# Where three biases are added in an attention layer, and who transposes the first two tiles of P

**Trace summary.** The page is one execution under the profiler, slowest core; times in us unless marked ns, Lnnn a source line. Parts: engine busy times, 40 slices in busy tenths (PEclk is TensorE's granted clock), DMA queues, the critical chain, the costliest instruction groups (busy, mean ns, idle before and its releaser), DMA issues.

```text
span 354.1 us, 5693 instructions; the slowest of 8 cores (351.1 to 354.1 us)
## 1 busy us (share of the span) xinstructions
PE 313.7 (89%) x1872; PEld 158.3 (45%) x1872; DVE 164.9 (47%) x335; ACT 152.8 (43%) x261; POOL 72.1 (20%) x82
## 2 busy tenths in 40 slices
PE   0898899997999359799999999999999999998960
PEld 0646774443455124344444444444444444444420
DVE  4404312364299953406153447152343677654560
ACT  0404221221367072564534574535446655565450
POOL 7910000001067800000010312030301233300011
PEclk9999999999899959999999999999999999999996
DMA  5999999999259464311343343233330546532332
GB/s 129 214 194 257 167 162 158 186 184 150 44 91 165 72 100 81 59 25 67 61 148 61 106 118 111 54 120 59 120 60 25 154 151 148 121 62 86 89 122 118
DMA packets 53645, 40.76 MB, mean 115 GB/s; under 512 B 43224, under 2 KB 43248, under 8 KB 53616
## 3 DMA queue, kind: packets, MB, share of 16 engines
q0 software_dynamic: 11328, 29.89, 37.3%
q1 hardware_dynamic: 42288, 10.50, 17.2%
HBM read 34.09 MB, written 8.39 MB: 120 GB/s over the span
## 4 chain that ended last, share of the span: by engine, by line
PE 77%; DMA 7%; DVE 6%; issue 6%; ACT 1%; POOL 0%; DVEq 0%; ACTq 0%; POOLq 0%; SPq 0%
PE pb L268 21%; PE pb L353 16%; PE pb L298 14%; PE pb L331 13%; DMA pT<-pn 5%; PE pb L251 4%; PE pb L237 4%; DVE pn L606 3%; DMA row<-x 2%; PE pb L321 2%; PE pb L224 2%; PE pb L286 1%; DVE row L618 1%; DVE ssum L588 1%; DVE xfm L537 1%
## 5 line engine op out<-in xcount | busy, mean ns | idle before, releaser
L298 PE MATMUL pb<-wv_sb,xfm 128*128 128x512 bf16 x256 | 61.7, 397 | 0.0
L331 PE MATMUL pb<-wo_sb,ao 128*128 128x512 bf16 x256 | 58.0, 379 | 1.9 <-ACT ao L444 1.9
L353 PE MATMUL pb<-swt_sb,cT 128*128 128x512 bf16 x256 | 57.4, 379 | 1.9 <-ACT swt_sb L476 1.9
L268 PE MATMUL pb<-xfm,wk_sb 128*128 128x512 bf16 x256 | 56.7, 379 | 0.0
L772 POOL TENSOR_TENSOR row<-row,bo_bc 128x1024 f32<-128x1024 f32 x16 | 37.6, 2364 | 67.6 <-DVE bo_bc L563 67.4
L768 POOL DMA_DIRECT2D y<-row x16 | 8.8, 553 | 185.5 <-DVE row L648 185.5
L648 DVE TENSOR_SCALAR row<-row,nmz,rstd 128x1024 f32<-128x1024 f32 x16 | 13.0, 812 | 65.4 <-ACT rstd L472 65.1
L606 DVE TENSOR_TENSOR pn<-pexp,rden 64x512 bf16<-64x512 bf16 x32 | 39.7, 1242 | 0.9 <-DVE rden L594 0.3
L353 PEld LDWEIGHTS pb<-swt_sb,cT 128*128 128x128 bf16 x256 | 25.0, 98 | 32.0 <-issue 2.1
L298 PEld LDWEIGHTS pb<-wv_sb,xfm 128*128 128x128 bf16 x256 | 25.5, 102 | 29.5 <-issue 5.1
L268 PEld LDWEIGHTS pb<-xfm,wk_sb 128*128 128x128 bf16 x256 | 24.9, 98 | 29.6
(11 more groups left out here) (57 smaller groups left out, 288.4 us busy)
## 6 DMA issues: line engine op xcount, KB each, us to landing
row<-x POOLq DMA_DIRECT2D x16, 512.0 KB, 5.6
y<-row POOLq DMA_DIRECT2D x16, 512.0 KB, 3.0
wq_sb<-wq POOLq DMA_DIRECT2D x8, 256.0 KB, 13.1
wk_sb<-wk POOLq DMA_DIRECT2D x1, 2048.0 KB, 33.9
wv_sb<-wv POOLq DMA_DIRECT2D x1, 2048.0 KB, 46.0
wo_sb<-wo POOLq DMA_DIRECT2D x1, 2048.0 KB, 58.6
stg<-x POOLq DMA_DIRECT2D x8, 256.0 KB, 33.0
wst<-wf POOLq DMA_DIRECT2D x8, 256.0 KB, 35.2
```

Of the source, the lines that this page charges most:

```text
L268: mm = e.matmul(bank[:, :], wt[:, k * D + m * 128: k * D + (m + 1) * 128], xfm[g % 2][:, k * 512:(k + 1) * 512], start=(k == 0), stop=(k = ...
L298: mm = e.matmul(bank[:, :], xfm[g % 2][:, k * 512 + j * 128: k * 512 + (j + 1) * 128], wv[:, k * D + hf * 512: k * D + (hf + 1) * 512], st ...
L331: mm = e.matmul(bank[:, :], ao[t % 2][:, k * 128:(k + 1) * 128], wo[:, k * D + hf * 512: k * D + (hf + 1) * 512], start=(k == 0), stop=(k ...
L353: mm = e.matmul(bank[:, :], cT[t % NCT][:, k * 128:(k + 1) * 128], swt[:, k * D + hf * 512: k * D + (hf + 1) * 512], start=(k == 0), stop= ...
```

**Old kernel.**

| what | value |
|---|---|
| median of 3 runs | 354.48 us |
| the profiled execution: its time, the span of its slowest core (6) | 355.67 us, 354.1 us |
| TensorE busy | 313.7 us, 89% of the span |
| VectorE, ScalarE, GpSimd busy | 47%, 43%, 20% |
| 0 to 50.4 us | transposes of x, Q of the first 8 tiles |
| 50.4 to 90 us | K, the first scores, V(0), the bias row |
| 90 to 128 us (slots 0 to 2) | TensorE busy 26.90 of 38.00 us, granted clock 0.90 |
| 128 to 144 us | TensorE busy 14.45 of 16.00 us, granted clock 0.85 |
| 144 to 323.4 us | TensorE busy 179.00 of 179.40 us, granted clock 1.00 |
| one bias addition on GpSimd (L772), x16 | 2.364 us each; the first at 86.9 us |
| landing of Wk, of bo (from issue at 12.0 and 14.6 us) | 33.9 and 59.3 us later |

**Task.**

```python
# x: (8, 2048, 1024); 8 heads of dk = 128; blocks of 64 tokens
q = (x @ Wq + bq).reshape(B, nb, 64, H, dk)     # k and v alike, with bk and bv
scores = einsum('bnqhd,bnkhd->bhnqk', q, k) * dk ** -0.5
probs = softmax(scores)
out = einsum('bhnqk,bnkhd->bnqhd', probs, v).reshape(B, S, D)
x = layernorm(x + out @ Wo + bo)
x = layernorm(x + x @ sign(Wf).T)
```

**Patch.** bv is added where the attention output is evicted: ScalarE evicts the first four heads with bv's column as the activation's bias, one instruction per head, and VectorE the other four with one addition. bo alone is added to x by GpSimd; it is loaded right after Wk, and the first eight additions come before the slots, each after TensorE has transposed its tile. The additions for tiles 8 to 15 wait for P of the same tile. The bias row is gone. P of tiles 0 and 1 is transposed by TensorE and evicted by ScalarE. The four transposes of x ahead of Q1 stand together, with their evictions among those of Q.

```diff
+P_ON_PE = 2
...
     u += [("QK", n) for n in range(21, 24)]
-    u += [("V", 0), ("V", 1)]
-    u += [("B", 0), ("B", 1)]
+    u += [("P", 0)] + [("V", 0), ("V", 1)]
...
-            def bo_effective():
...
+            def p_transpose(t):
+                if t == 0:
+                    e.wait_ge(dve_idb, 1)
+                e.wait_ge(dve_pn, t + 1)
+                bank = take("P", t)[:, :].bitcast(BF16)
+                for h in range(H):
+                    mm = e.transpose(bank[:, h * 128:(h + 1) * 128],
+                                     pn[t % 2][:, h * 128:(h + 1) * 128], ident_bf[:, :])
+                mm.then_inc(pe_p, 1)
...
             def attn_out(t):
                 e.wait_ge(act_v, 2 * t + 2)
-                e.wait_ge(d_pT[t % 2], 16 * (t // 2 + 1))
+                if t < P_ON_PE:
+                    e.wait_ge(act_p, t + 1)
+                else:
+                    e.wait_ge(d_pT[t % 2], 16 * (t // 2))
...
             def out_proj(t):
-                e.wait_ge(act_ao, 2 * t + 2)
+                if t == 0:
+                    e.wait_ge(d_wo, 16)
+                e.wait_ge(act_ao, t + 1)
                 for hf in range(2):
                     bank = take("O", 2 * t + hf)
                     for k in range(KC):
+                        if hf == 0 and k == 4:
+                            e.wait_ge(dve_ao, t + 1)
...
+            for t in range(4, 8):
+                transpose_x(t)
             for half in range(2):
-                transpose_x(4 + 2 * half)
-                transpose_x(5 + 2 * half)
                 q1_half(half)
...
+            p_transpose(0)
             v(0)
-            bo_effective()
             for t in range(NT):
...
                     v(t + V_AHEAD)
+                if t == 0:
+                    p_transpose(1)
...
+            def p_evict(t):
+                e.wait_ge(pe_p, t + 1)
+                e.copy(pT[t % 2][:, :], bank_of("P", t)[:, :].bitcast(BF16)).then_inc(act_p, 1)
...
             def ao_evict(t):
                 if t >= 2:
                     e.wait_ge(pe_o, 2 * (t - 1))
-                for hf in range(2):
-                    e.wait_ge(pe_a, 2 * t + hf + 1)
-                    e.copy(ao[t % 2][:, hf * 512:(hf + 1) * 512],
-                           bank_of("A", 2 * t + hf)[:, :]).then_inc(act_ao, 1)
+                e.wait_ge(pe_a, 2 * t + 1)
+                for h in range(4):
+                    op = e.activation(ao[t % 2][:, h * 128:(h + 1) * 128],
+                                      bank_of("A", 2 * t)[:, h * 128:(h + 1) * 128], AF.Identity,
+                                      bias=bcol[:, 64 + h:65 + h], scale=1.0)
+                op.then_inc(act_ao, 1)
...
+            def ao_evict(t):
+                if t >= 2:
+                    e.wait_ge(pe_o, 2 * (t - 1))
+                e.wait_ge(pe_a, 2 * t + 2)
+                e.tensor_tensor(ao[t % 2][:, 512:1024].rearrange("p (h q) -> p h q", h=4),
+                                bank_of("A", 2 * t + 1)[:, :].rearrange("p (h q) -> p h q", h=4),
+                                bass.AP(bcol, 68, [[128, 128], [1, 4], [0, 128]]), ALU.add).then_inc(dve_ao, 1)
...
-            bo_effective()
             for t in range(NT):
+                ao_evict(t)
                 if t >= Y_BEHIND:
                     normalize(t - Y_BEHIND)
...
-            p_transpose(0)
-            p_transpose(1)
             x_transpose(8)
...
             def bias(t):
+                if t == 0:
+                    e.wait_ge(d_bo, 16)
                 e.wait_ge(d_x[t % NR], 16 * (t // NR + 1))
+                if t < NR:
+                    e.wait_ge(pe_t, 2 * t + 2)
+                else:
+                    e.wait_ge(dve_pn, t + 1)
                 e.tensor_tensor(row[t % NR][:, :], row[t % NR][:, :], bo_bc[:, :], ALU.add).then_inc(gp_bias, 1)
...
             w_load(wk, wk_h, d_wk)
+            e.dma_start(bo_bc[:, :], bass.AP(bo_t, 0, [[0, 128], [1, D]])).then_inc(d_bo, 16)
             w_load(wv, wv_h, d_wv)
             w_load(wo, wo_h, d_wo)
-            e.dma_start(bo_bc[:, :], bass.AP(bo_t, 0, [[0, 128], [1, D]])).then_inc(d_bo, 16)
...
-            e.wait_ge(dve_b, 2)
-            bias(0)
-            wf_stage(4)
...
-            bias(7)
-            x_stage(15)
+            for t in range(NR):
+                bias(t)
+            for i in range(NWS, KC):
+                wf_stage(i)
+            for t in range(12, 16):
+                x_stage(t)
             for t in range(NT):
                 store(t)
...
-                if 2 <= t and t - 2 + NR < NT:
-                    bias(t - 2 + NR)
+                if NR <= t + 6 < NT:
+                    bias(t + 6)
```

More of the change, by code:

```diff
@@ L60, in bank_order @@
     u += [("QK", n) for n in range(8)]
-    u += [("T", i) for i in range(8, 12)] + [("Q1", i) for i in range(4)]
-    u += [("T", i) for i in range(12, 16)] + [("Q1", i) for i in range(4, 8)]
+    u += [("T", i) for i in range(8, 16)]
+    u += [("Q1", i) for i in range(8)]
     u += [("QK", n) for n in range(8, 18)] + [("S", 0)] + [("QK", n) for n in range(18, 21)] + [("S", 1)]
     u += [("QK", n) for n in range(21, 24)]
-    u += [("V", 0), ("V", 1)]
-    u += [("B", 0), ("B", 1)]
+    u += [("P", 0)] + [("V", 0), ("V", 1)]
     for t in range(NT):
@@ L71, in bank_order @@
             u += [("V", 2 * (t + V_AHEAD)), ("V", 2 * (t + V_AHEAD) + 1)]
+        if t == 0:
+            u += [("P", 1)]
         u += [("QK", n) for n in first]
@@ L137, in build_program @@
         bcol = sb("bcol", [128, 128], F32)
-        bvr = r1c[0]
         bo_bc = sb("bo_bc", [128, D], F32)
@@ L163, in build_program @@
         d_y = [sem(f"d_y{i}") for i in range(NR)]
-        pe_t, pe_qk, pe_q1, pe_b = sem("pe_t"), sem("pe_qk"), sem("pe_q1"), sem("pe_b")
+        pe_t, pe_qk, pe_q1 = sem("pe_t"), sem("pe_qk"), sem("pe_q1")
         pe_v, pe_s, pe_a, pe_o, pe_f = sem("pe_v"), sem("pe_s"), sem("pe_a"), sem("pe_o"), sem("pe_f")
-        pe_w = sem("pe_w")
+        pe_w, pe_p = sem("pe_w"), sem("pe_p")
         act_t, act_qk, act_q1 = sem("act_t"), sem("act_qk"), sem("act_q1")
+        act_p = sem("act_p")
         act_v, act_exp, act_ao, act_sign = sem("act_v"), sem("act_exp"), sem("act_ao"), sem("act_sign")
         act_cen, act_sq, act_ln, act_rstd = sem("act_cen"), sem("act_sq"), sem("act_ln"), sem("act_rstd")
-        dve_t, dve_qk, dve_q1, dve_b = sem("dve_t"), sem("dve_qk"), sem("dve_q1"), sem("dve_b")
-        dve_brt, dve_bcol, dve_bvr, dve_set = sem("dve_brt"), sem("dve_bcol"), sem("dve_bvr"), sem("dve_set")
+        dve_t, dve_qk, dve_q1, dve_ao = sem("dve_t"), sem("dve_qk"), sem("dve_q1"), sem("dve_ao")
+        dve_brt, dve_bcol, dve_set = sem("dve_brt"), sem("dve_bcol"), sem("dve_set")
         dve_max, dve_sub, dve_sum, dve_rec, dve_pn = (
@@ L196, in evicted @@
                 return qk_evicted(i)
-            if stage in ("T", "Q1"):
-                even, odd = {"T": (act_t, dve_t), "Q1": (act_q1, dve_q1)}[stage]
+            if stage in ("T", "Q1", "A"):
+                even, odd = {"T": (act_t, dve_t), "Q1": (act_q1, dve_q1), "A": (act_ao, dve_ao)}[stage]
                 return (odd if i % 2 else even), i // 2 + 1
-            return {"S": dve_sub, "B": dve_b, "V": act_v, "A": act_ao, "F": dve_z, "O": dve_r1,
-                    "W": act_sign}[stage], i + 1
+            return {"S": dve_sub, "V": act_v, "F": dve_z, "O": dve_r1,
+                    "W": act_sign, "P": act_p}[stage], i + 1
         def bank_of(stage, i):
@@ L301, in v @@
                     mm.then_inc(pe_v, 1)
-            def bo_effective():
-                e.wait_ge(d_wo, 16)
-                e.wait_ge(dve_bvr, 1)
-                for hf in range(2):
[L307 to L312, removed]
+            def p_transpose(t):
[7 more added lines that the diff above has]
+                mm.then_inc(pe_p, 1)
             def attn_out(t):
                 e.wait_ge(act_v, 2 * t + 2)
-                e.wait_ge(d_pT[t % 2], 16 * (t // 2 + 1))
+                if t < P_ON_PE:
+                    e.wait_ge(act_p, t + 1)
+                else:
+                    e.wait_ge(d_pT[t % 2], 16 * (t // 2))
                 for hf in range(2):
@@ L482, in scalar_program @@
             e.wait_ge(dve_bcol, 12)
-            for n in range(0, 8, 2):
-                qk_evict(n)
+            qk_evict(0)
+            qk_evict(2)
+            qk_evict(4)
+            x_evict(4)
+            qk_evict(6)
+            x_evict(5)
+            x_evict(6)
+            x_evict(7)
             for half in range(2):
-                x_evict(4 + 2 * half)
-                x_evict(5 + 2 * half)
                 q1_evict(4 * half)
@@ L496, in scalar_program @@
             exp(1)
+            p_evict(0)
             v_evict(0)
@@ L504, in scalar_program @@
                     v_evict(t + V_AHEAD)
+                if t == 0:
+                    p_evict(1)
                 for n in first:
@@ L530, in setup @@
                 e.wait_ge(dve_bcol, 12)
```

(22 more changed lines are left out.)

**Effect.** Run time went down by 2.6%.

The changed kernel took 345.82 us (median of four runs, 344.95 to 347.48); the kernel before took 355.0 us beside it. The ratio is 0.974 with a 95% interval of 0.9703 to 0.9777: faster by 2.6%, about 9.2 us. The prediction was 335.7 us with a range of 332 to 341. The direction was right; the gain was half of the 18.8 us forecast, and the time lies outside the range.

What follows compares the result with a forecast made beforehand. The prediction took TensorE to set the time, gapless from 144 us on, so gains must come earlier: 22.9 us off its path, less 1.1, about 1 and about 2 us added, net 18.8, giving 335.7 us, range 332 to 341.

Steps and rivals of the forecast that it cites:

- waits for transposed P: TensorE's waits for transposed P before 144 us, put down to GpSimd's additions: 12.6 us off the path.
- bias row: The bias row's work on TensorE, counted as 3.5 us off the path.
- slow matmuls after stalls: TensorE matmuls at 5.21 and 5.85 us instead of 3.62 after the stalls: 3.8 us off the path.
- gaps among the x transposes: Two TensorE gaps among the x transposes, 1.25 and 1.45 us: most of them, say 2.3 us, off the path.
- wait for the attention output, early slots: TensorE's wait for the attention output: 0.7 us off the path.
- two P transposes on TensorE: Two P transposes added to TensorE's path, 2 x 0.53 = 1.1 us, by the 16 weight transposes in 1.06.
- wait for V's eviction: A TensorE wait for V's eviction, once hidden by the bias row: about 1 us added to the path.
- new waits in the early slots: Waits that early slots, now shorter than their DMA chain allows, will show anew: about 2 us added.
- slow writes of P: VectorE's pair of multiplies writing P takes 14.28 us, a free pair 1.39; held up by GpSimd's additions to x.
- fear of a slower kernel: VectorE's half of the attention output late in every slot, 16 times 1.5 us, about 360 us; slower 0.02.

**Why the prediction was wrong in size and right in direction.**

The main cause of the gain: P of tile 0 no longer comes by a DMA that is caught in the loads of the weights. In the kernel before its transpose landed 12.7 us after its issue, the longest of all:

```profile
DMA to landing us min/median/max: 3.1/3.2/12.7
```

It landed at 87.7 us, 0.6 us behind the last of the early loads, and on all eight cores 0.5 to 0.7 us behind it. TensorE filled part of this time with the bias row (L309) and stood still for 2.25 us more; the third line is the later wait for P of tile 3:

```profile
82.26 3.62 PE L309 MATMUL pb<-wo_sb,r1c 128*128 128x512 bf16 x16
88.13 0.74 PE L321 MATMUL pb<-pT,v_tm 128*128 128x128 bf16 x8 [2.25 <-DMA pT<-pn]
...
127.52 1.01 PE L321 MATMUL pb<-pT,v_tm 128*128 128x128 bf16 x8 [9.76 <-DMA pT<-pn]
```

In the two traces (slowest cores) this shows as 2.25 us of wait, 3.45 us of row and 1.6 us of slow matmuls in V(1) gained, less 0.9 us of transposes and 1.0 us of a new wait for V: 5.4 us. In the mean of the eight cores it is 3.5 us, about as much as the waits for P of tiles 2 and 3 shrank on balance (10.3 to 6.5 us), so that it is the larger part is shown by undoing it and not by the traces. With that one part undone (P of tiles 0 and 1 transposed by DMA) the ratio to the kernel before is 0.996 instead of 0.974, so 7.7 us of the 9.2 hang on it. The second part is the move of GpSimd's additions ahead of the slots: with the additions back in the slots the ratio is 0.988, so 4.9 us hang on it. The two overlap with the other parts, so they do not have to add up.

The main cause of the shortfall: the change made a new wait of its own. GpSimd's additions used to space out its loads; without them it issues five loads at once from 101.7 us, P of tile 3 follows at 105.95 us, its DMA transpose takes 12.5 us where 3.1 is usual, and TensorE stands for 7.5 us. Holding three of the five loads back until that transpose is done took the ratio from 0.974 to 0.954, 7.1 us, and the wait went to 0 to 0.7 us. That is 0.954 x 354.48 = 338.2 us on the kernel before of the forecast, inside the range of 332 to 341; the other terms together are then 2.5 us off.

Term by term, on the slowest core of each profile (354.1 and 345.9 us):

| term of the forecast | forecast, us | measured, us |
|---|---|---|
| waits for transposed P | 12.6 gained | 12.6 - 7.5 = 5.1 gained |
| bias row | 3.5 gained | 3.45 gained |
| slow matmuls after stalls | 3.8 gained | V(1) 1.6 and V(3) 1.2 gained, F(0) 1.7 lost: 1.1 |
| gaps among the x transposes | 2.3 gained | 1.2 gained (K starts at 49.17 instead of 50.39) |
| wait for the attention output, early slots | 0.7 gained | 0.7 to 1.5: 0.8 lost |
| two P transposes on TensorE | 1.1 lost | 0.9 lost (0.45 each in the chain of waits) |
| wait for V's eviction | 1 lost | 1.0 lost |
| new waits in the early slots | 2 lost | counted in the first line |
| sum | 18.8 gained | 8.1 gained; the spans differ by 8.2 |

Of the 10.7 us that are missing here, 5.5 are the waits for P (with the 2 us allowed for new ones), 2.7 the slow matmuls, 1.5 the attention output and 1.1 the x transposes.

- The step that failed was "about 2 us for waits that the early slots, now shorter than their DMA chain allows, will show anew". The place was right and the size was not: 7.5 us. No working stands behind the 2 us, and nothing in the prediction asks what GpSimd would issue, and when, once it was free. The old trace had the warning: P(0)'s transpose, issued under the weight loads, took 12.7 us to land.
- The slow writes of P were rightly put down to GpSimd's additions, though the longest pair did not start with their run, which began at 86.9 us: it ran beside the last five of the eight. The changed kernel shows 1.39 us for the pair of multiplies that took 14.28; with the additions back in the slots it took 14.72 again, and TensorE stood 10.1 us. From the additions in the slots to the additions away and the loads held, the ratio falls from 0.988 to 0.954, 11.9 us. The old trace had 9.8 and 0.6 us of waits for P of tiles 3 and 2 and 2.2 us of slow matmuls in V(3) behind them, 12.6 in sum (by chance the figure of the three waits). The Trainium skill has the mechanism ("SBUF — State Buffer", section "Who interferes with whom"): a VectorE instruction with two SBUF inputs contends with a GpSimd instruction that reads SBUF, and one with at most one SBUF input outside the two-port modes does not. The traces agree: the multiply of two SBUF tiles was held, while a reduction beside an addition kept its 0.69 us.
- The 12.6 us of waits were all booked on those additions. 2.25 us of them were a wait for P of tile 0, which ended before the held multiplies began; of what was changed, only the transposes on TensorE could remove it. The term's size was right by luck: the change had a remedy for both causes.
- The bias row was counted as 3.5 us on the path by itself. It was not: with P by DMA, its matmuls put back changed the ratio from 0.996 to 0.993, so it filled time in which TensorE would have waited for P of tile 0. It counts only because P comes from TensorE; put back there, the ratio went from 0.974 to 0.979, about 1.8 us, though these two intervals overlap.
- The attention output's early waits grew, from 0.7 to 1.5 us. ScalarE evicts it in order, behind the centring and squaring of the tile before: in slot 1 its squares end at 95.7 us and the eviction starts then. The fear of a slower kernel, that VectorE's half would come late in every slot, did not come true: from 145 us on the slots kept their lengths, 19.92 us for slot 4 before and after.
- The x transposes now stand together, and run into their loads: waits of 0.45 and 1.74 us took the place of gaps of 1.25 and 1.45 us, 0.5 us less. The other 0.7 us of the 1.2 is that the first of the four starts at 28.97 instead of 29.73 us. In the mean of the eight cores K starts 1.2 us earlier too.
- The line of the slow matmuls was read from one core before and hangs on the cores compared. V(1) was slow on two of the eight cores before and is on none now. V(3) behind the wait for P of tile 3 took 5.4 us in the mean of the cores before and takes 5.5 us now. F(0) took 5.30 us on two cores before and on one now, so its loss of 1.7 us is not the change's.

**What to carry to other kernels.**

When work is taken off an engine that also issues DMAs, list what it issues next and when: its old work may have been what kept the loads apart. A short transfer on the critical path should not be issued behind a burst of prefetches that nobody needs soon; one wait that holds the prefetch back until the short transfer is done was worth 7.1 us here. And work that fills a wait is free until the wait is gone, so value two such removals together and not each by itself.

**What the hardware showed.**

- A DMA transpose of 128 x 1024 bf16 took 3.1 us to land in the quiet stretches, 12.5 us when issued 1.6 us after a burst of five loads (512 KB of f32 each in memory), and 15.2 us under the weight loads. Part of it is seen at the issue, which took 8.23 us instead of 1.2. With P of tiles 0 and 1 by DMA, GpSimd's loads moved 618 packets with 1.12 MB between 77 and 84 us and the transposes 647 packets with 0.17 MB; alone, between 87.2 and 88.2 us, the transposes moved 1042 packets with 0.26 MB, the size of one. So the two shared by packets, nearly one for one, and the transposes' packets are small. At 647 in 7 us the 1042 packets of one transpose take about 11 us, an estimate from these counts. The Trainium skill says in "DMA: Bandwidth & Descriptors", section "Issuing engines are not separate DMA queues", that DMAs started by ScalarE, SyncE or GpSimd run on the same 16 DMA engines and interleave. The trace agrees, with 618 and 647 packets in the same 7 us: a queue of its own did not shield the transpose.
- In all eight profiles together, on every core, 638 DMA transposes were issued while a load or store of GpSimd's queue was under way. None of them landed before the last of the transfers that were under way at its issue: each came 0.03 to 5.8 us behind that. In the kernel before alone these are 84 cases, so the prediction could have read it there.
- VectorE's held pair of multiplies was not let in between GpSimd's additions as soon as one ended. In the kernel before, the first multiply of the 14.28 us pair took 3.63 us, and the second was done only at 123.9 us, after GpSimd's last addition in the row, which ended at 122.6 us, although GpSimd had issued a load for 0.57 us in between.
- TensorE's granted clock was 0.57 from 114 to 119 us, in the wait for P, and 0.74 from 119 to 124 us, after it, on the way from the lower (1.2 GHz) back to the upper (2.4 GHz) of its two levels. F(0) took 5.30 us on two cores of the kernel before, on one of the changed kernel (granted clock 0.66 and 0.69 in its two halves) and on three with the loads held, where P had not been waited for. F(0) follows TensorE's wait of 1.9 us for the signs; on the other cores it took 3.61 us behind the same wait. Whether its slow stretch comes from that wait was not tried.
